# The end of block 3: GpSimd's last rstd, tile 15's residual, the token sums and the order of the late projections

## The chip, the cores and the metric

The kernel runs on one core of a Trainium2 chip. The metric is the device time of one execution in microseconds (us); the median of 3 runs is 129.31 us (128.94 to 129.53).

## The reference, cut to what matters

Two batches of 1024 tokens with 256 features pass through two layers. Each batch has its own expert, chosen by an index.

```
h = gelu(x @ Wi + bi)                      # 256 -> 1024
r = h @ Wo + bo + x                        # 1024 -> 256, residual
y = (r - mean(r)) * rsqrt(var(r) + 1e-12)
hs = y * gamma + beta                      # per expert
U_o, V_o = gram_schmidt(U), gram_schmidt(V)   # 256 x 32 each
basis = U_o @ V_o.T
pooled = hs.mean(over the tokens of a batch)
strength = sigmoid(relu(pooled @ w1.T + b1) @ w2.T + b2) * sigmoid(score)
response = ((hs @ basis) @ basis.T[:, :32]) @ resp_w.T + resp_b + safety_bias
out = hs + strength * response
```

So nothing of a batch's output can be finished before all its 1024 tokens are normalized and summed: the gate (`strength`) needs the mean over them.

## The kernel before, in words

The 2048 tokens are 16 tiles of 128 tokens (0 to 15), in 4 blocks of 4 tiles; blocks 0 and 1 are batch 0, blocks 2 and 3 batch 1. TensorE does every product with rounded operands (fp32r) split into a high and a low part: three products stand for one, hi x hi, hi x lo and lo x hi. For x the parts are `xT_hi` and `xT_lo`, 128 features by tokens, kept for two blocks at a time.

Every engine has its instructions in an order written out by hand, with semaphores between the engines; an engine works strictly in that order, so an instruction that waits holds up all that stand behind it on its engine.

Per block TensorE computes eight units of the up projection (`up_unit`), ScalarE applies gelu, VectorE takes the low part. The down projection of blocks 0 to 2 is made transposed (`down_half`). In block 3 it is made tile by tile (`down_tile`, L1011): a product with `bo_sta` and `bo_mov` that puts the bias into the bank (L1026) and 24 products of 256 columns (L1030) into `dn[d % 2]`. Small pieces of other work are placed between these products by `beside(t, n)`.

For tile 14 and 15 the layer norm goes: `ln_sum` (L659) on VectorE adds the bank and x into `xr`; `ln_partial` (L663) makes the statistics and `ln_moments` (L667) the mean and variance; `ln_guard` (L680) adds epsilon; `ln_gamma` (L693) subtracts the mean and multiplies by gamma; `inv_std` (L366) on GpSimd raises the variance to the power -0.5, which gives rstd; `ln_beta` (L702) on VectorE multiplies by rstd and adds beta. For tile 15 the result goes to `hs_last`.

The response of a group of tokens goes through: transposes of hs (`hs_transposes`, `last_transposes`), their copy out of the bank by ScalarE (`th_evac`, which also gives the sums over the tokens), the projection `project(j)` on TensorE, its high part on ScalarE (`proj_hi(j)`), its low part on VectorE (`proj_rest(j)`), then `response(j)` on TensorE. The projection pieces are, in the order j = 0 to 5: block 0, block 1, tiles 12 and 13, block 2, tile 14, tile 15. The responses j = 0 to 8 are for tiles 0-1, 2-3, 4-5, 6-7, 12-13, 8-9, 10-11, 14, 15.

A response is finished in one of two ways: `final(j)` on VectorE (L723), or for j = 1, 3 and 6 a pair: `scale_final(m)` on ScalarE (L493) multiplies by strength and `add_final(m)` on GpSimd (L370) adds hs. SP stores each in the order of j, but for j = 6, which ScalarE's queue stores (L580).

The gate of batch 1 needs the sums over the tokens of tiles 8 to 15. ScalarE's copies give those up to tile 14. GpSimd adds these and beta's part into `SUM_REST` (L399 to L401), in the program between `add_final(1)` and the last `inv_std`. Tile 15's sum is made by TensorE from the gamma product and rstd (`last_sums`, L1188) and copied by VectorE into `SUM_LAST` (L904). `gate_hidden(1, False)` and `gate_hidden(1, True)` (L1198) are the first gate matmul over both parts, `gate_relu` ScalarE's ReLU, `gate_out` (L1217) the second matmul, `gate_tanh` the sigmoid by tanh, `gate_strength` (L716) the strength.

Of the kernel before, what the change touches and what calls it, by code (L numbers as in the profile page):

```python
# [5 lines left out]
P = 128  # L6
# [10 lines left out]
GH = 64  # L17
# [23 lines left out]
def cond_seq_kernel(nc, x, itok, score, Wi, bi, Wo, bo, gamma, beta, U, V, safety_bias,  # L41
# [8 lines left out]
    with ExitStack() as ctx:  # L50
# [41 lines left out]
        rstd = sb("rstd", [P, NT])  # L92
        idx = sb("idx", [1, B], I32)
        ident = sb("ident", [P, P])
        below = sb("below", [P, P])
        half_neg = sb("half_neg", [P, TB])
        half_pos = sb("half_pos", [P, 1])
# [228 lines left out]
        @block.gpsimd  # L326
        def _(pool):
            g = nc.gpsimd
            count = {}

            def finish(ins, done=pool_seq, n=1):


                count[done.name] = count.get(done.name, 0) + n
                ins.then_inc(done, n)
                pool.wait_ge(done, count[done.name])


            finish(g.memset(ident[:], 0.0))
            finish(g.affine_select(out=ident[:], in_=ident[:], compare_op=ALU.not_equal, fill=1.0, base=0,  # L340
                                   pattern=[[-1, P]], channel_multiplier=1), consts)
            finish(g.memset(below[:], 1.0))
            finish(g.affine_select(out=below[:], in_=below[:], compare_op=ALU.is_gt, fill=0.0, base=0,
                                   pattern=[[-1, P]], channel_multiplier=1), consts)
            finish(g.memset(half_pos[:], 0.5))
            finish(g.memset(ones[:], 1.0))
            finish(g.memset(half_neg[:], -0.5))
            finish(g.memset(neg_two[:], -2.0))
            finish(g.memset(bias_raw[:], 0.0), consts)
            finish(g.memset(bo_mov[:].bitcast(F32), 0.0))  # L350
            finish(g.memset(bo_sta[:].bitcast(F32), 0.0), consts)

            def gs_factor(i):

                pool.wait_ge(row_done, i + 1)
                d = gs_row[:, i % 2, i:i + 1]
                last = i == R - 1
                finish(g.tensor_tensor(gs_n[:, i:i + 1], d, half_pos[0:2 * R, :], ALU.pow),  # L358
                       norms_in if last else pool_seq)
                if last:  # L360
                    return
                finish(g.tensor_tensor(gs_ne[:, i:i + 1], gs_n[:, i:i + 1], gs_guard[:, i:i + 1], ALU.add))  # L362
                finish(g.tensor_tensor(gs_p[:, i:i + 1], gs_ne[:, i:i + 1], neg_two[0:2 * R, :], ALU.pow))  # L363
                finish(g.tensor_tensor(gs_k[:, i:i + 1], gs_p[:, i:i + 1], gs[:, i:i + 1], ALU.mult), f_done)  # L364

            def inv_std(d, n):  # L366
                pool.wait_ge(stat_done, d + n)
                finish(g.tensor_tensor(rstd[:, d:d + n], ve[:, d:d + n], half_neg[:, 0:n], ALU.pow), rstd_done, n)  # L368

            def add_final(m):  # L370

                d = RESP_ORDER[POOL_PAIRS[m]][0]
                pool.wait_ge(fin_act, m + 1)
                finish(g.tensor_tensor(xr[:, d:d + 2, :], scaled[:, m % 2, :, :], xr[:, d:d + 2, :], ALU.add), fin_pool)  # L374

            def gs_next(blk, phase, n):

                i = gs_at.get((blk, phase, n), R)
                if i + 1 < R:
                    gs_factor(i + 1)  # L380

            gs_factor(0)
            gs_next(0, "start", 0)
            for blk in range(NB):
                for it in range(NI):
                    gs_next(blk, "up", it)
                gs_next(blk, "turn", 0)
                for t in range(TB):
                    if blk >= 1 and t == RSTD_AT[blk]:
                        inv_std((blk - 1) * TB, TB)  # L390
                    gs_next(blk, "down", t)
            for d in range(CB * TB, NT):
                if d == NT - 1:
                    add_final(0)
                    add_final(1)
                    pool.wait_ge(th_out, KH * NB + KH)
                    pool.wait_ge(sum_act, 1)
                    rest = hs_sum[:, SUM_REST, :]
                    finish(g.tensor_tensor(rest, hs_sum[:, BPS, :], hs_sum[:, SUM_BETA, :], ALU.add))  # L399
                    finish(g.tensor_tensor(rest, rest, hs_sum[:, BPS + 1, :], ALU.add))  # L400
                    finish(g.tensor_tensor(rest, rest, hs_sum[:, BPS + 2, :], ALU.add), sum_pool)  # L401
                inv_std(d, 1)
            add_final(2)

        @block.scalar
        def _(act):
# [161 lines left out]
            proj_hi(2)  # L568
            th_evac(NB)
            proj_hi(3)  # L570
            proj_hi(4)
            gate_relu(1)
            gate_tanh(1)
            th_evac(NB + 1)

            scale_final(2)
            proj_hi(5)
            d = RESP_ORDER[POOL_PAIRS[2]][0]
# [4 lines left out]
        def _(dve):  # L583
# [50 lines left out]
            def bo_split():  # L634

                dve.wait_ge(bo_in, 16)
                dve.wait_ge(consts, 4)
                v.tensor_copy(bo_sta[0:2, :], bo_sgn[:].to_broadcast([2, P]))
                link(v.tensor_copy(bo_hi2[:], bo2[:]))
                v.scalar_tensor_tensor(out=bo_mov[0:2, :], in0=bo2[:], scalar=ident[0:2, 1:2],  # L640
                                       in1=bo_hi2[:].bitcast(F32), op0=ALU.mult, op1=ALU.subtract,
                                       reverse1=True).then_inc(bo_done, 1)
# [16 lines left out]
                    v.tensor_tensor(xr[:, d, :], rows, xr[:, d, :], ALU.add).then_inc(r_done, 1)  # L659

            def ln_partial(d):
                dve.wait_ge(r_done, d + 1)
                v.bn_stats(bn6[:, d, :], xr[:, d, :]).then_inc(bn_done, 1)  # L663

            def ln_moments(d):
                dve.wait_ge(bn_done, d - ACT_STATS + 1)
# [16 lines left out]
            def ln_gamma(d):  # L683

                if d % TPS == 0:
                    dve.wait_ge(rows_in[d // TPS], 32)
                if d < ACT_STATS:
                    dve.wait_ge(sq_done, d + 1)
                    mu, center = neg_mu[:, d:d + 1], ALU.add
                else:  # L690
                    dve.wait_ge(mv_done, d - ACT_STATS + 1)
                    mu, center = mv[:, d, 0:1], ALU.subtract
                v.scalar_tensor_tensor(out=xr[:, d, :], in0=xr[:, d, :], scalar=mu,  # L693
                                       in1=gb[:, d // TPS, 0, :], op0=center, op1=ALU.mult)\
                 .then_inc(y_done, 1)

# [196 lines left out]
            ln_beta(NT - 2)  # L893
            final(2)

            ln_sum(NT - 1)
            ln_partial(NT - 1)
            ln_moments(NT - 1)
            ln_scale(NT - 1)
# [1 line left out]
            proj_rest(2)  # L901
            ln_beta(NT - 1)
            dve.wait_ge(sum_pe, 1)
            v.tensor_copy(hs_sum[:, SUM_LAST, :], tp[1][:, 0:KH]).then_inc(sum_dve, 1)  # L904
            proj_rest(3)
            proj_rest(4)
            gate_strength(1)
            final(4)
            final(5)
            proj_rest(5)  # L910
            final(7)
# [3 lines left out]
        def _(pe):  # L915
# [95 lines left out]
            def down_tile(d):  # L1011
# [10 lines left out]
                else:  # L1022
                    order = [(k, part) for k in range(NI) for part in parts]
                if d == CB * TB:
                    pe.wait_ge(bo_done, 1)
                nc.tensor.matmul(dn[d % 2][:, 0:H], bo_sta[:], bo_mov[:], start=True, stop=False)  # L1026
                for n, (k, (h, w)) in enumerate(order):
                    if t == 0:
                        pe.wait_ge(hlo_done if h is h_lo else gelu_done, blk * NI + k + 1)
# [86 lines left out]
            def beside(t, n):  # L1116
# [23 lines left out]
                    nc.tensor.matmul(misc[0:96, 0:H], vtv[:].rearrange("p j r -> p (j r)"), ur[:],  # L1140
                                     start=True, stop=True).then_inc(alg_pe, 1)
                if (t, n) == (0, 10):
                    gate_hidden(0, False)
                    gate_hidden(0, True)
                if (t, n) == (0, 20):
                    gate_out(0)
                if (t, n) == (2, 1):
# [47 lines left out]
                                            rstd[:, NT - 1:NT], start=True, stop=True)  # L1195
                last.then_inc(sum_pe, 1)

            def gate_hidden(b, last_part):  # L1198

                parts = ((0, 1), (SUM_REST, SUM_LAST))[b]  # L1200
                if b == 0:
                    pe.wait_ge(gate_dve, 1)
                    pe.wait_ge(hlo_done, CB * NI + NI - 2)
                    pe.wait_ge(th_out, KH * BPS)
                elif last_part:
                    pe.wait_ge(sum_dve, 1)
                else:
                    pe.wait_ge(sum_pool, 1)
                    pe.wait_ge(fin_act, 2)
                for k in range(KH):  # L1210
                    last = nc.tensor.matmul(misc[0:GH, 4:5], w1T[:, k, :], hs_sum[:, parts[last_part], k:k + 1],  # L1211
                                            start=(not last_part and k == 0),
                                            stop=(last_part and k == KH - 1))
                if last_part:
                    last.then_inc(z_done, 1)

            def gate_out(b):  # L1217
                pe.wait_ge(g_act, 2 * b + 1)
# [3 lines left out]
            def response(j):  # L1222
# [12 lines left out]
                elif j == 4:  # L1235
                    pe.wait_ge(fin_dve, 2)
                elif j == 5:
                    pe.wait_ge(r_done, NT)
                elif j == 6:
                    pe.wait_ge(sum_dve, 1)  # L1240
                for t in range(n):
# [29 lines left out]
                    for t in range(TB):  # L1271
                        down_tile(blk * TB + t)
            project(3)
            project(4)
            gate_hidden(1, False)
            last_sums()
            response(4)
            gate_hidden(1, True)
            last_transposes()
            gate_out(1)  # L1280
            response(5)
            response(6)
            response(7)
            project(5)
            response(8)


# [22 lines left out]
```

## Time and profile before

| | us |
|---|---|
| median of 3 runs | 129.31 |
| lowest, highest | 128.94, 129.53 |
| the profiled execution | 128.89 |
| its span | 127.2 |
| TensorE matmul busy | 120.1 (94%) |
| VectorE busy | 85.7 (67%) |
| ScalarE busy | 78.8 (62%) |
| GpSimd busy | 69.6 (55%) |

The span runs from the first to the last event of the core; the time of the execution is 1.7 more. PE is TensorE, DVE VectorE, ACT ScalarE, POOL GpSimd and SP the engine that issues most transfers. A busy matmul row is not TensorE at its peak, as the ends of matmuls are modelled and overlap.

### The profile page before, as it was taken

The numbers are of one execution on the slowest core, as the hardware profiler recorded it, in microseconds if no ns is written. First come the engines' busy times: TensorE is split into PE (matmuls) and PEld (weight loads), VectorE is DVE, ScalarE is ACT, GpSimd is POOL, SyncE is SP. The second block draws the span as 40 slices with busy tenths as digits, with TensorE's granted clock in tenths as the row PEclk, the third lists the DMA queues.
The fourth block names the chain that finished last, engine by engine and source line by source line (L and its number), as shares of the span: only waits on it lengthen the run. The fifth ranks groups of instructions, "written<-read, shape, count | busy, mean of one in ns | idle before, by whom it ended". The sixth has DMA issues, their size and how long they took to land.

```text
span 127.2 us, 2198 instructions
## 1 busy us (share of the span) xinstructions
PE 120.1 (94%) x638; PEld 98.7 (78%) x638; DVE 85.7 (67%) x281; ACT 78.8 (62%) x178; POOL 69.6 (55%) x153
## 2 busy tenths in 40 slices
PE   4979999999999999999999999999999999999860
PEld 4958888788888888888888888888899759795740
DVE  2376789654446976565699649187856689798580
ACT  4147998096868996729699940577997115426230
POOL 6156657265776557879566669654553031266130
PEclk9999999999999999999999999999999999999955
DMA  2779957994000000000000000000000000006245
GB/s 51 219 204 339 196 160 133 394 348 165 5 0 0 5 0 0 0 0 0 0 0 8 0 0 0 0 0 0 5 0 0 0 0 0 5 30 233 72 138 198
DMA packets 9732, 9.24 MB, mean 73 GB/s; under 512 B 1693, under 2 KB 9463, under 8 KB 9719
## 3 DMA queue, kind: packets, MB, share of 16 engines
q1 hardware_dynamic: 9174, 8.80, 23.6%
q10 hardware_dynamic: 544, 0.30, 0.8%
q8 instruction: 5, 0.08, 0.3%
q14 instruction: 9, 0.07, 0.1%
HBM read 7.00 MB, written 2.10 MB: 72 GB/s over the span
## 4 chain that ended last, share of the span: by engine, by line
PE 88%; DMA 3%; POOL 2%; SPq 2%; issue 1%; DVE 1%; ACT 1%; POOLq 0%; DVEq 0%
PE dn L1064 26%; PE up L1007 19%; PE dn L1030 9%; PE tp L1007 9%; PE misc L1007 4%; PE up L1182 4%; DMA wi_raw<-in_L_cond_Wi 3%; PE up L968 3%; PE tp L943 2%; PE dn L1082 2%; PE tp L928 2%; POOL xr L374 1%; PE misc L1211 1%; PE tp L1242 1%; PE up L1242 1%
## 5 line engine op out<-in xcount | busy, mean ns | idle before, releaser
L358 POOL TENSOR_TENSOR gs_n<-gs_row,half_pos 64x1 f32<-64x1 f32 x32 | 22.3, 697 | 26.9 <-DVE gs_row L617 26.7
L625 DVE SCALAR_TENSOR_TENSOR gs<-gs_row,gs_k,gs 64x32 f32<-64x32 f32 x31 | 7.5, 242 | 22.8 <-POOL gs_k L364 22.6
L363 POOL TENSOR_TENSOR gs_p<-gs_ne,neg_two 64x1 f32<-64x1 f32 x31 | 17.6, 569 | 2.4
L436 ACT ACTIVATE h_hi<-up,biT 128x512 fp32r<-128x512 f32 x20 | 14.0, 700 | 5.7 <-PE up L1007 3.4
L1064 PE MATMUL dn<-h_hi,wo_hi 128*128 128x512 f32 x48 | 15.9, 393 | 0.0
L1064 PE MATMUL dn<-h_hi,wo_lo 128*128 128x512 f32 x48 | 15.8, 393 | 0.0
L1064 PE MATMUL dn<-h_lo,wo_hi 128*128 128x512 f32 x48 | 15.6, 392 | 0.0
L646 DVE TENSOR_TENSOR h_lo<-up,h_hi 128x512 fp32r<-128x512 f32 x20 | 13.6, 679 | 2.2 <-ACT up L438 2.2
L1007 PE MATMUL up<-xT_hi,wi_hi 128*128 128x512 f32 x36 | 14.5, 402 | 0.0
L1007 PE MATMUL up<-xT_lo,wi_hi 128*128 128x512 f32 x36 | 14.0, 390 | 0.0
L438 ACT ACTIVATE up<-up,biT 128x512 f32<-128x512 f32 x20 | 13.3, 667 | 0.0
L368 POOL TENSOR_TENSOR rstd<-ve,half_neg 128x1 f32<-128x1 f32 (+1 forms) x7 | 5.6, 798 | 12.4 <-DVE ve L676 5.4
L362 POOL TENSOR_TENSOR gs_ne<-gs_n,gs_guard 64x1 f32<-64x1 f32 x31 | 9.8, 316 | 2.4
L1007 PE MATMUL up<-xT_hi,wi_lo 128*128 128x512 f32 x36 | 11.1, 390 | 0.0
L428 ACT ACTIVATE hsT<-tp 128x512 f32<-128x512 f32 (+2 forms) x10 | 4.8, 487 | 10.0 <-PE tp L943 10.0
L1064 PEld LDWEIGHTS dn<-h_hi,wo_hi 128*128 128x128 f32 x48 | 9.0, 188 | 1.8
L1064 PEld LDWEIGHTS dn<-h_hi,wo_lo 128*128 128x128 f32 x48 | 9.0, 188 | 1.7
L1064 PEld LDWEIGHTS dn<-h_lo,wo_hi 128*128 128x128 f32 x48 | 8.9, 188 | 1.8
L1030 PE MATMUL dn<-wo_hi,h_lo 128*128 128x256 f32 x32 | 8.7, 303 | 0.0
L1030 PE MATMUL dn<-wo_hi,h_hi 128*128 128x256 f32 x32 | 8.6, 299 | 0.0
L1030 PE MATMUL dn<-wo_lo,h_hi 128*128 128x256 f32 x32 | 8.6, 294 | 0.0
L364 POOL TENSOR_TENSOR gs_k<-gs_p,gs 64x1 f32<-64x1 f32 x31 | 7.1, 228 | 2.4
(188 smaller groups left out, 284.0 us busy)
## 6 DMA issues: line engine op xcount, KB each, us to landing
xr<-in_x SPq DMA_DIRECT2D x4, 512.0 KB, 8.4
wo_raw<-in_L_cond_Wo SPq DMA_DIRECT2D x2, 1024.0 KB, 8.1
out<-xr SPq DMA_DIRECT2D x6, 256.0 KB, 2.3
wi_raw<-in_L_cond_Wi SPq DMA_DIRECT2D x4, 256.0 KB, 3.6
wi_raw<-in_L_cond_Wi SPq DMA_DIRECT2D x1, 1024.0 KB, 6.3
gb<-in_L_cond_gamma SPq DMA_DIRECT2D x2, 128.0 KB, 4.8
gb<-in_L_cond_beta SPq DMA_DIRECT2D x2, 128.0 KB, 6.2
out<-xr ACTq DMA_DIRECT2D x1, 256.0 KB, 2.6
```

The lines of the kernel that those rows point to most:

```text
L358: finish(g.tensor_tensor(gs_n[:, i:i + 1], d, half_pos[0:2 * R, :], ALU.pow), norms_in if last else pool_seq)
L362: finish(g.tensor_tensor(gs_ne[:, i:i + 1], gs_n[:, i:i + 1], gs_guard[:, i:i + 1], ALU.add))
L363: finish(g.tensor_tensor(gs_p[:, i:i + 1], gs_ne[:, i:i + 1], neg_two[0:2 * R, :], ALU.pow))
L364: finish(g.tensor_tensor(gs_k[:, i:i + 1], gs_p[:, i:i + 1], gs[:, i:i + 1], ALU.mult), f_done)
L368: finish(g.tensor_tensor(rstd[:, d:d + n], ve[:, d:d + n], half_neg[:, 0:n], ALU.pow), rstd_done, n)
L436: nc.scalar.activation(h_hi[:, it, :], unit_bank[it][:], ACT.Gelu, bias=bias)\
L438: nc.scalar.activation(unit_bank[it][:], unit_bank[it][:], ACT.Gelu, bias=bias)\
L625: v.scalar_tensor_tensor(out=gs[:, cols], in0=gs_row[:, i % 2, cols], scalar=gs_k[:, i:i + 1], in1=gs[:, cols], op0=ALU.mult, op1=ALU.subt ...
L646: v.tensor_tensor(h_lo[:, u % NI, :], unit_bank[u % NI][:], h_hi[:, u % NI, :].bitcast(F32), ALU.subtract).then_inc(hlo_done, 1)
L1007: last = nc.tensor.matmul(unit_bank[it][:], w[:, b, k, cut], xs[:, s, k, :], start=(n == 0), stop=(n == len(order) - 1))
L1030: last = nc.tensor.matmul(dn[d % 2][:, 0:H], h[:, k, cut], w[:, b, k, :], start=False, stop=(n == len(order) - 1))
L1064: last = nc.tensor.matmul(dn[half][:], w[:, b, k, cut], h[:, k, :], start=(n == 0), stop=(n == len(order) - 1))
```

## The change

Four edits at the end of block 3, all in the hand-written order.

1. GpSimd. The first two small sums of `SUM_REST` no longer wait for tile 14's sums, only the third does. `add_final(1)` moves from ahead of the sums to behind the last `inv_std`.
2. Tile 15's x is added by TensorE: four more products in its bank, `xT_hi` and `xT_lo` against an identity `ident_r` (two halves of 128 features each). `ln_sum` of tile 15 is gone; its statistics and its gamma product read the bank. `ident_r` is copied by VectorE once, in block 2.
3. VectorE's copy of tile 15's sums is now an addition of `SUM_REST`; the first gate matmul of batch 1 takes one part, not two.
4. Order. On TensorE: `last_sums`, the gate matmul, `response(4)`, the last transposes, the second gate matmul, and then `project(4)`, `response(5)`, `response(6)`, `project(5)`, `response(7)`, `response(8)`. On ScalarE and VectorE the pieces of `project(4)` move behind the gate's.

```diff
@@ GpSimd
                 if d == NT - 1:
                     add_final(0)
-                    add_final(1)
-                    pool.wait_ge(th_out, KH * NB + KH)
+                    pool.wait_ge(th_out, KH * NB)
                     pool.wait_ge(sum_act, 1)
                     rest = hs_sum[:, SUM_REST, :]
                     finish(g.tensor_tensor(rest, hs_sum[:, BPS, :], hs_sum[:, SUM_BETA, :], ALU.add))
                     finish(g.tensor_tensor(rest, rest, hs_sum[:, BPS + 1, :], ALU.add))
+                    pool.wait_ge(th_out, KH * NB + KH)
                     finish(g.tensor_tensor(rest, rest, hs_sum[:, BPS + 2, :], ALU.add), sum_pool)
                 inv_std(d, 1)
+            add_final(1)
             add_final(2)
@@ ScalarE
             proj_hi(3)
-            proj_hi(4)
             gate_relu(1)
             gate_tanh(1)
             th_evac(NB + 1)
-
+            proj_hi(4)
             scale_final(2)
@@ VectorE
                 dve.wait_ge(consts, 4)
+                v.tensor_copy(ident_r[:], ident[:]).then_inc(bo_done, 1)
...
             def ln_partial(d):
-                dve.wait_ge(r_done, d + 1)
-                v.bn_stats(bn6[:, d, :], xr[:, d, :]).then_inc(bn_done, 1)
+                if d == NT - 1:
+                    dve.wait_ge(down_done, d + 1)
+                    v.bn_stats(bn6[:, d, :], dn[d % 2][:, 0:H]).then_inc(bn_done, 1)
+                else:
+                    dve.wait_ge(r_done, d + 1)
+                    v.bn_stats(bn6[:, d, :], xr[:, d, :]).then_inc(bn_done, 1)
...
-                v.scalar_tensor_tensor(out=xr[:, d, :], in0=xr[:, d, :], scalar=mu,
+                rows = dn[d % 2][:, 0:H] if d == NT - 1 else xr[:, d, :]
+                v.scalar_tensor_tensor(out=xr[:, d, :], in0=rows, scalar=mu,
                                        in1=gb[:, d // TPS, 0, :], op0=center, op1=ALU.mult)\
...
-            ln_sum(NT - 1)
             ln_partial(NT - 1)
             ln_moments(NT - 1)
             ln_scale(NT - 1)
 
             proj_rest(2)
             ln_beta(NT - 1)
             dve.wait_ge(sum_pe, 1)
-            v.tensor_copy(hs_sum[:, SUM_LAST, :], tp[1][:, 0:KH]).then_inc(sum_dve, 1)
+            dve.wait_ge(sum_pool, 1)
+            v.tensor_tensor(hs_sum[:, SUM_LAST, :], tp[1][:, 0:KH], hs_sum[:, SUM_REST, :], ALU.add)\
+             .then_inc(sum_dve, 1)
             proj_rest(3)
-            proj_rest(4)
             gate_strength(1)
             final(4)
+            proj_rest(4)
             final(5)
             proj_rest(5)
             final(7)
@@ TensorE, down_tile
                 if d == CB * TB:
-                    pe.wait_ge(bo_done, 1)
+                    pe.wait_ge(bo_done, 2)
                 nc.tensor.matmul(dn[d % 2][:, 0:H], bo_sta[:], bo_mov[:], start=True, stop=False)
+                if d == NT - 1:
+                    for xs in (xT_hi, xT_lo):
+                        for k in range(KH):
+                            nc.tensor.matmul(dn[d % 2][:, k * P:(k + 1) * P], xs[:, blk % 2, k, cut], ident_r[:],
+                                             start=False, stop=False)
@@ TensorE, the end (gate_hidden(1) now waits for sum_dve and takes SUM_LAST alone)
             project(3)
-            project(4)
-            gate_hidden(1, False)
             last_sums()
+            gate_hidden(1)
             response(4)
-            gate_hidden(1, True)
             last_transposes()
             gate_out(1)
+            project(4)
             response(5)
             response(6)
+            project(5)
             response(7)
-            project(5)
             response(8)
```

`response(5)`, which reuses tile 15's bank, waits for its gamma product (`y_done`) instead of its sum (`r_done`).

## Rows read from the trace of the kernel before

**Rows 1.** The page's chain that ended last, shares by engine.
```profile
PE 88%; DMA 3%; POOL 2%; SPq 2%; issue 1%; DVE 1%; ACT 1%; POOLq 0%; DVEq 0%
```
**Rows 2.** Instructions in time, 115 to 118.5: start us, length us, engine, line, operation.
```profile
115.33 1.27 POOL L374 TENSOR_TENSOR xr<-scaled,xr 128x512 f32<-128x512 f32 x1 [1.61 <-ACT scaled L501]
...
115.43 0.42 DVE L659 TENSOR_TENSOR xr<-dn,xr 128x256 f32<-128x256 f32 x1 [0.42 <-PE dn L1030]
...
115.89 0.43 DVE L663 BATCH_NORM_STATS2 bn<-xr 128x6 f32<-128x256 f32 x1
...
116.64 0.47 DVE L693 SCALAR_TENSOR_TENSOR xr<-xr,mv,gb 128x256 f32<-128x256 f32 x1
116.68 0.49 POOL L399 TENSOR_TENSOR hs_sum<-hs_sum 128x2 f32<-128x2 f32 x1
116.95 0.60 PE L1182 MATMUL dn<-hsT,urep 128*96 128x128 f32 x4
...
117.80 0.54 POOL L368 TENSOR_TENSOR rstd<-ve,half_neg 128x1 f32<-128x1 f32 x1
...
118.44 0.58 PE L1194 MATMUL tp<-rstd,xr 128*128 128x1 f32 x4 [0.28 <-issue]
118.44 0.48 DVE L705 SCALAR_TENSOR_TENSOR hs_last<-xr,rstd,gb 128x256 f32<-128x256 f32 x1 [0.87 <-POOL rstd L368]
```
**Rows 3.** Instructions in time, 119 to 121.3.
```profile
119.05 0.16 DVE L904 COPY hs_sum<-tp 128x2 f32<-128x2 f32 x1
...
119.29 0.39 PE L1211 MATMUL misc<-hs_sum,w1T 128*64 128x1 f32 x4
...
119.72 0.26 ACT L461 ACTIVATE h<-misc,b1c 64x1 f32<-64x1 f32 x1 [1.81 <-PE misc L1211]
...
120.03 0.38 PE L1219 MATMUL misc<-h,w2rep 64*128 64x1 f32 x2
...
120.34 0.50 PE L1242 MATMUL dn<-resp_rhs,proj 128*128 128x256 f32 x2
120.44 0.26 ACT L466 ACTIVATE act_t<-misc,b2h 128x1 f32<-128x1 f32 x1 [0.47 <-PE misc L1219]
...
121.05 0.75 DVE L728 SCALAR_TENSOR_TENSOR xr<-up,strength,xr 128x512 f32<-128x512 f32 x1
...
121.29 0.69 ACT L501 ACTIVATE scaled<-tp,strength 128x512 f32<-128x512 f32 x1 [0.31 <-PE tp L1242]
```
**Rows 4.** The chain in time, two late pieces: start us, length us, what.
```profile
121.47 0.87 PE up L1182 x4
...
123.62 0.48 DVE xr L728
```
**Rows 5.** Windows: stretch, busy us (instructions) of each engine, TensorE's clock, DMA share, GB/s.
```profile
118.00:118.50 0.50, 0.23 (x4) 0.17 (x3) 0.06 (x1) 0.00 (x0) 0.34 (x1) 1.00 0.61 203
120.50:120.75 0.25, 0.25 (x3) 0.25 (x4) 0.01 (x1) 0.25 (x2) 0.00 (x0) 0.96 0.00 0
122.60:126.10 3.50, 0.58 (x1) 0.29 (x1) 1.26 (x3) 0.03 (x1) 0.78 (x1) 0.50 0.90 301
```
**Rows 6.** DMA issues from 121 on: count, KB each, us to landing.
```profile
out<-xr SPq DMA_DIRECT2D x2, 128.0 KB, 2.7
```
**Rows 7.** The chain in time, eight transposes in block 3.
```profile
105.34 0.87 PE tp L943 x8
```
**Rows 8.** Instructions in time, 111.2 to 113.5.
```profile
111.28 0.47 DVE L693 SCALAR_TENSOR_TENSOR xr<-xr,mv,gb 128x256 f32<-128x256 f32 x1
...
111.50 0.65 POOL L368 TENSOR_TENSOR rstd<-ve,half_neg 128x1 f32<-128x1 f32 x1 [2.05 <-DVE ve L680]
...
112.45 1.27 POOL L374 TENSOR_TENSOR xr<-scaled,xr 128x512 f32<-128x512 f32 x1 [0.30 <-ACT scaled L501]
...
113.17 0.85 DVE L705 SCALAR_TENSOR_TENSOR xr<-xr,rstd,gb 128x256 f32<-128x256 f32 x1
```
**Rows 9.** All beta operations (L705): duration ns least, median, greatest.
```profile
L705 DVE SCALAR_TENSOR_TENSOR xr<-xr,rstd,gb x15: 466/471/847, 53.9 to 113.2; 128x256 f32<-128x256 f32 x15
```

More of the change, by code:

```diff
@@ L94, in cond_seq_kernel @@
         ident = sb("ident", [P, P])
+        ident_r = sb("ident_r", [P, P], F32R)
         below = sb("below", [P, P])
@@ L1142, in beside @@
                 if (t, n) == (0, 10):
-                    gate_hidden(0, False)
-                    gate_hidden(0, True)
+                    gate_hidden(0)
                 if (t, n) == (0, 20):
@@ L1196, in last_sums, with gate_hidden @@
                 last.then_inc(sum_pe, 1)
-            def gate_hidden(b, last_part):
-                parts = ((0, 1), (SUM_REST, SUM_LAST))[b]
+            def gate_hidden(b):
                 if b == 0:
@@ L1204, in gate_hidden @@
                     pe.wait_ge(th_out, KH * BPS)
-                elif last_part:
+                else:
                     pe.wait_ge(sum_dve, 1)
-                else:
-                    pe.wait_ge(sum_pool, 1)
                     pe.wait_ge(fin_act, 2)
[L1210 to L1215, printed above, removed]
+                parts = ((0, 1), (SUM_LAST,))[b]
+                for n, part in enumerate(parts):
+                    for k in range(KH):
+                        last = nc.tensor.matmul(misc[0:GH, 4:5], w1T[:, k, :], hs_sum[:, part, k:k + 1],
+                                                start=(n == 0 and k == 0),
+                                                stop=(n == len(parts) - 1 and k == KH - 1))
+                last.then_inc(z_done, 1)
             def gate_out(b):
@@ L1237, in response @@
                 elif j == 5:
-                    pe.wait_ge(r_done, NT)
+                    pe.wait_ge(y_done, NT)
                 elif j == 6:
```

## The prediction

> **What bounds the kernel now.** I read the page's chain first, then the time-ordered view of the last 12 us by engine, then clock and DMA in the same stretch. The chain is 88% TensorE [rows 1]: until the last tile of the down projection ends, TensorE is never idle, so what is added to it there is paid in full. Behind it comes a tail of short handovers. In [rows 2] tile 15 goes through VectorE (sum at 115.43, statistics at 115.89, gamma product at 116.64), but its rstd starts on GpSimd only at 117.80: GpSimd is in the pair addition of 115.33 until 116.60 and then in three small sums. VectorE's beta operation and TensorE's two-column sums both start at 118.44, 0.10 after that rstd. From there [rows 3] the gate runs: copy of the sums (119.05), gate matmul (119.29), ReLU (119.72), second matmul (120.03), tanh (120.44), and the first final of batch 1 (121.05). The last projection ends at 122.34 and the last final starts at 123.62, 1.28 later [rows 4]. TensorE's clock falls from full to its lower level (1.2 GHz) near 120.72: the quarter of a microsecond from 120.50 has a mean of 0.96, that is full for 92% of it and half after that [rows 5]. The DMA engines are 90% busy from 122.60 to 126.10 [rows 5], and a late store lands 2.7 after its issue [rows 6]: the end hangs on the last final and on a nearly full store stream.
>
> The sum is made against the profiled execution (128.89, span 127.2); the median of the runs is 129.31, so a difference is added to 129.31. In what follows, times are places in that span.
>
> **1. x of tile 15 by TensorE (added work on the path).** Four products of 128 columns join the tile. No row shows one of this kind (128 columns, rounded operands). Below, nothing. Nearest in shape: transposes against the identity, eight in 0.87, so 0.11 each [rows 7], 0.44 for four. Above: the last projection's passes take 0.22 at half clock [rows 4], 0.11 at full, and such a full-precision product takes two: 0.87 for four. I take **0.45**, and keep 0 to 0.87. Everything that follows the down projection begins 0.45 later. The Trainium skill, "TensorE: Matmul & The Clock Gate", section "LDWEIGHTS (loading the stationary operand)", gives the columns of the weights divided by 1.2 GHz for a load, 107 ns for 128; by that the four would cost 0.43, as the transposes do.
>
> The identity copy on VectorE in block 2 is one short operation while TensorE has half a stage of work queued; an end of nil, above it 0.2 (a VectorE copy of two columns takes 0.16 [rows 3]) if that cover were gone. I take nil.
>
> **2. VectorE's chain.** The sum of 115.43 goes: the statistics start in its place, 115.43 + 0.45 = 115.88. Reading the bank instead of SBUF I cost at nothing: of one kind of operation on 256 columns, the beta operation (SBUF) and the last final (bank) both take 0.48 [rows 2, 4]; bounds 0 and 0.1. The gamma product starts 0.75 after the statistics [rows 2], at 116.63.
>
> **3. rstd at once.** GpSimd now has only the three sums before it, of which the last waits for tile 14's transposes; they were evacuated well before tile 15's statistics. For tile 14, where GpSimd was free, the rstd started 0.22 after the gamma product and took 0.65 [rows 8]. So: start 116.85, end 117.50, against 118.34 now: 0.84 gained, after having paid the 0.45. TensorE, without the tile-14 projection that began at 116.95 [rows 2], is free at 117.40 and starts the two-column sums at 117.60. TensorE idles for 0.2 there and again until the gate matmul, a wait that response(4) and project(4) fill now.
>
> **4. What becomes late: the beta operation.** Behind rstd, GpSimd's next instruction is now the pair addition that used to be over. What it waits for from ScalarE is long there; GpSimd goes on 0.08 after its last operation (116.60 to 116.68 [rows 2]), so it starts at 117.58. VectorE's beta operation of tile 15 starts 0.10 behind the same rstd, at 117.60. The trace has this meeting once: the addition of 112.45 with the beta operation of 113.17, which took 0.85 and ended at 114.02, 1.57 after the addition's start [rows 8], while the median of these operations is 0.471 and 0.847 its maximum [rows 9]. Both read two SBUF operands. The reverse is there too: a sum of two columns on GpSimd took 0.49 beside the gamma product of 116.64, which had started 0.04 before it [rows 2], so whoever is first holds the other up. Here GpSimd is first by 0.02. I take the loss: beta ends at 117.58 + 1.57 = **119.15** instead of 118.08. In its cheapest form this costs nothing (VectorE is first), in its dearest 1.07. The Trainium skill says so as well, "GPSIMD Engine Reference", section "1. Specifications": GpSimd's SBUF interfaces are shared with VectorE, with contention for instructions with two SBUF inputs. By that rule and by the row, this speaks against putting the addition right behind rstd.
>
> **5. The gate.** The closing addition of the sums stands behind beta in VectorE's queue. It reads one bank operand and one SBUF operand like a final; price 0.16 as the copy [rows 3] (bounds 0.16 to 0.2). Ends 119.31; gate matmul at 119.35, against 119.29. The 0.84 gained at rstd is used up. TensorE's queue behind this wait holds response(4), the last transposes, the second gate matmul, project(4), responses 5 to 8: all of them wait. ReLU is 0.43 behind the gate matmul, the second matmul 0.31 behind that (120.09), but gate matmuls (0.39), response(4) (0.27, the gap between 119.02 and 119.29 which it fills [rows 2, 3]) and two transposes (0.22) lie before it, so I take 120.15: 0.12 later than now. Tanh 120.56, first final 121.17 (now 121.05).
>
> **6. Late projections.** project(4) comes 0.31 behind the second gate matmul, 120.46. At full clock it would take 0.43; the clock falls at 120.72 if it falls where it does now, so 0.26 at full and 0.34 at half: 121.06. Responses 5 and 6, 0.95 from start to the scaling behind them today (120.34 to 121.29 [rows 3]), put the scaling at 122.01 and leave TensorE at 121.92. project(5), 0.87: 122.79, against 122.34. The last final starts 1.28 later, 124.07: **0.45 later** than 123.62. ScalarE's tile-14 piece, moved behind the transposes' copy, and VectorE's, moved between the finals, are hidden by this wait; without it they cost about 0.25 (part B below).
>
> **7. Stores.** First store of the end 0.12 later, last one 0.45, ScalarE's pair some 0.7; same bytes, same landing of 2.7. The stream starts less dense and catches up: the end moves by 0.3 to 0.5. I take 0.4. The pair whose addition moved is stored at 118.9, an idle time of the DMA engines; it costs nothing, and SP's queue is free again before the next final.
>
> Sum: +0.45 (products), -0.46 (the step from the sum to the statistics), -0.94 (rstd 0.22 instead of 1.16 behind the gamma product), +0.11 (rstd takes 0.65 for 0.54) brings rstd 0.84 earlier; +1.07 (beta held up), the loss of response(4)'s cover and the fall of the clock over project(4) turn that into +0.4: **129.7**.
>
> **Rivals.**
> A, forecast: 45%, its own range 129.3 to 130.0.
> B, VectorE gets its read in first, or GpSimd's addition needs longer to begin reading: beta ends at 118.08, the closing sum starts 0.61 behind the two-column sums, 118.21, the gate matmul 0.24 behind it, 118.45; second matmul 119.3, first final 120.32 (0.73 earlier). project(4) 119.61 to 120.04 at full clock, the scaling near 120.9, its ScalarE successor at 121.6, VectorE's last rest at 121.9, last final at 122.86 (0.76 earlier). The second store of the end is only 0.5 earlier, because VectorE's tile-14 piece (0.24) now lies between the finals, and the stream that it starts is full; so -0.6, **128.7**. For it: the margin is 0.02 and GpSimd's times are rough. Against: GpSimd is ahead, and the row in which VectorE came first had it 0.04 ahead. 27%.
> C, as A, but the added products cost 0.87 like full-precision ones: +0.4, **130.1**. For it: the nearest rows with a real product at 128 columns. Against: all weights and operands are of the one-pass kind. 13%.
> D, slower, through the clock: in A, TensorE has almost nothing from 117.6 to 119.35 where it now has response(4) and project(4). If the clock falls by 119.3 instead of 120.72, response(4), the transposes, project(4) and the first of the next responses run at half: 0.27 + 0.22 + 0.26 more, less what was cold anyway, about 0.7: **130.4**. It decides once the fall comes before project(4)'s start. Against: now the clock is at 1.00 in a half microsecond with only 0.23 of matmuls [rows 5], and stays there for two more. 15%.
>
> **Numbers.** Likeliest 129.7. Range 128.6 to 130.4: B's centre and D's are just inside. A measurement of this kernel can tell about 0.5% from no change, that is below 128.66 or above 129.96. Faster: somewhat under half of B and a little for costs under my values, 0.20. Slower: D, most of C, a fifth of A, 0.34. The rest, 0.46, is within 0.5%.
>
> **What would show it.** Step 1: the four products in 0.4 to 0.5 of TensorE. Step 3: rstd of tile 15 starting near 116.85, ending before 117.6. Step 4: the beta operation of tile 15 over 1.2 long, beside a GpSimd addition that starts within 0.05 of it; if it takes 0.48, I am in B. Step 5: gate matmul near 119.35. Step 6: the clock's fall before or inside project(4), last final near 124.07. I am wrong if beta is not held up, or if the clock stays full beyond 121.5 so that project(5) costs 0.43.

## The result, and the profile after

| | median us | runs | ratio to the kernel before, 95% interval |
|---|---|---|---|
| before | 129.14 | 20 | |
| changed | 129.95 | 20 | 1.0052 (1.0034 to 1.0069) |

The change makes the kernel slower by 0.52%, some 0.67 us by that ratio; the two medians are 0.81 apart. Two executions of e4 below, 131.58 and 131.71, belong to a slower state and are left out of its ratio. The profiled execution of the changed kernel has a span of 128.33, that of the kernel before 127.18. The page's chain, which answers to [rows 1], now has VectorE in second place:

```profile
PE 90%; DVE 6%; issue 1%; POOL 0%; ACT 0%; POOLq 0%; DVEq 0%
```

The two profiled executions already differ in their position before they come to the end of block 3: the eight transposes there, 105.34 in [rows 7], start here at 105.95. The identity copy in block 2 isn't the reason, as e3 below has no such copy, began as slowly as this execution, and has them at 105.94. So a place of the trace after is compared with one before less 0.61. Chain in time, start, length, what:

```profile
105.95 0.87 PE tp L951 x8
...
110.69 0.39 PE dn L1038 x4
```

The four products for tile 15's x (L1038) take 0.39. The instructions of the changed kernel's trace that answer to [rows 2, 3]:

```profile
116.48 0.43 DVE L666 BATCH_NORM_STATS2 bn<-dn 128x6 f32<-128x256 f32 x1 [0.41 <-PE dn L1043]
...
117.23 0.47 DVE L700 SCALAR_TENSOR_TENSOR xr<-dn,mv,gb 128x256 f32<-128x256 f32 x1
117.46 0.54 POOL L369 TENSOR_TENSOR rstd<-ve,half_neg 128x1 f32<-128x1 f32 x1
...
118.08 1.26 POOL L375 TENSOR_TENSOR xr<-scaled,xr 128x512 f32<-128x512 f32 x1
118.19 1.43 DVE L712 SCALAR_TENSOR_TENSOR hs_last<-xr,rstd,gb 128x256 f32<-128x256 f32 x1
...
119.66 0.16 DVE L911 TENSOR_TENSOR hs_sum<-tp,hs_sum 128x2 f32<-128x2 f32 x1
...
119.87 0.39 PE L1222 MATMUL misc<-hs_sum,w1T 128*64 128x1 f32 x4 [1.19 <-DVE hs_sum L911]
...
120.85 0.38 PE L1229 MATMUL misc<-h,w2rep 64*128 64x1 f32 x2
```

rstd (L369) ends at 118.00, less 0.61 that is 117.39: 0.95 earlier than 118.34. Right behind it, at 118.08, GpSimd's pair addition starts, and tile 15's beta operation (L712), 0.11 later, takes 1.43 instead of 0.48. TensorE idles 1.19 for the closing addition behind it, and the gate matmul starts at 119.87, less 0.61 119.26. It was at 119.29: nothing of the 0.95 is left, and response(4), which used to stand before it, now stands behind it. Here is the end, on VectorE and its neighbours:

```profile
121.87 0.75 DVE L735 SCALAR_TENSOR_TENSOR xr<-up,strength,xr 128x512 f32<-128x512 f32 x1
...
122.65 0.29 DVE L720 TENSOR_TENSOR proj<-dn,proj 32x128 fp32r<-32x128 f32 x1
...
122.97 0.75 DVE L735 SCALAR_TENSOR_TENSOR xr<-dn,strength,xr 128x512 f32<-128x512 f32 x1
...
123.76 0.29 DVE L720 TENSOR_TENSOR proj<-up,proj 32x128 fp32r<-32x128 f32 x1
124.08 0.48 DVE L735 SCALAR_TENSOR_TENSOR xr<-dn,strength,xr 128x256 f32<-128x256 f32 x1
124.10 0.39 PE L1252 MATMUL tp<-resp_rhs,proj 128*128 128x256 f32 x1 [0.71 <-DVE proj L720]
...
124.52 0.48 DVE L735 SCALAR_TENSOR_TENSOR xr<-tp,strength,hs_last 128x256 f32<-128x256 f32 x1
```

The first final starts 0.21 later than before (121.87 - 0.61 against 121.05), the last 0.29 later (123.91 against 123.62). Between the first two finals now stands tile 14's VectorE piece (122.65). Window of the changed kernel, columns as in [rows 5]:

```profile
121.80:122.60 0.80, 0.80 (x9) 0.73 (x7) 0.77 (x2) 0.52 (x3) 0.00 (x0) 1.00 0.00 0
```

TensorE's clock is still full there, where I had it at half. Both engines are busy nearly all of the 0.80, so this line alone doesn't say which of them leads. The waits do: TensorE's last response (124.10) had to wait 0.71 for VectorE's last piece. In this execution the row of finals goes by VectorE.

The end of the span is another matter. Three windows of the changed kernel's stores, and one of the kernel before:

```profile
123.55:124.30 0.75, 0.20 (x1) 0.19 (x1) 0.69 (x3) 0.00 (x0) 0.75 (x1) 1.00 0.96 328
124.35:124.65 0.30, 0.14 (x1) 0.00 (x0) 0.30 (x2) 0.00 (x0) 0.10 (x1) 1.00 0.10 27
124.70:127.00 2.30, 0.00 (x0) 0.00 (x0) 0.31 (x1) 0.00 (x0) 0.00 (x0) 0.79 1.00 334
```

```profile
122.80:125.90 3.10, 0.58 (x1) 0.29 (x1) 1.12 (x3) 0.00 (x0) 0.58 (x1) 0.50 0.99 330
```

Before the change the DMA engines are full from the first final's store on. In the changed kernel there is a hole of some 0.3 between the first store and the second, where tile 14's VectorE piece holds up the second final, and behind it they are full again. The first final comes 0.21 later and the end stands another 0.33 further from it: together the 0.54 by which the aligned end is later (22.38 against 21.84 behind the transposes).

### The profile page after: what moved, and what is told of

The parts are those of the page before. It is cut to its first block, busy times and chain, and to the rows that moved or that the text cites. A ratio compares the mean times of both kernels' runs of the same rounds, so it can differ in the third digit from the quotient of the medians.

```text
span 128.3 us, 2199 instructions
## 1 busy us (share of the span) xinstructions
PE 120.5 (94%) x638; PEld 99.0 (77%) x638; DVE 87.0 (68%) x281; ACT 79.0 (62%) x178; POOL 69.3 (54%) x153
## 4 chain that ended last, share of the span: by engine, by line
PE 90%; DVE 6%; issue 1%; POOL 0%; ACT 0%; POOLq 0%; DVEq 0%
PE dn L1077 26%; PE up L1015 19%; PE dn L1043 10%; PE tp L1015 8%; PE misc L1015 4%; PE up L1194 3%; PE up L928 3%; PE tp L936 3%; PE up L976 3%; PE tp L951 3%; PE dn L1095 2%; DVE xr L735 2%; DVE hs_last L712 1%; PE misc L1222 1%; PE up L1252 1%
## 5 line engine op out<-in xcount | busy, mean ns | idle before, releaser
L369 POOL TENSOR_TENSOR rstd<-ve,half_neg 128x1 f32<-128x1 f32 (+1 forms) x7 | 5.6, 799 | 12.4 <-DVE ve L682 5.4
L712 DVE SCALAR_TENSOR_TENSOR xr<-xr,rstd,gb 128x256 f32<-128x256 f32 x15 | 7.2, 528 | 1.1 <-POOL rstd L369 1.1
```

The source lines that it names most:

```text
L712: v.scalar_tensor_tensor(out=o, in0=xr[:, d, :], scalar=rstd[:, d:d + 1], in1=gb[:, d // TPS, 1, :], op0=ALU.mult, op1=ALU.add)\
```

## The experiments

To compare traces, each line of the table takes the start of the eight transposes in block 3 as zero. "End" is the end of the span. All columns but the last are of one profiled execution; the last compares many executions with those of the kernel before in the same session, so it isn't the ratio of two numbers of this document.

| kernel | gate matmul | first final | last final | end | first final to end | ratio to before, interval |
|---|---|---|---|---|---|---|
| before | 13.95 | 15.71 | 18.28 | 21.84 | 6.13 | |
| changed | 13.92 | 15.92 | 18.57 | 22.38 | 6.46 | 1.0052 (1.0034 to 1.0069) |
| e1 addition behind beta | 12.98 | 14.99 | 17.64 | 21.43 | 6.44 | 0.9943 (0.9917 to 0.9969) |
| e2 beta's row in a bank | 12.98 | 14.97 | 17.63 | 21.42 | 6.45 | 0.9950 (0.9924 to 0.9975) |
| e3 GpSimd's order alone | 14.06 | 15.82 | 18.22 | 21.97 | 6.15 | 1.0001 (0.9970 to 1.0032) |
| e4 VectorE adds x | 14.05 | 16.05 | 19.00 | 22.44 | 6.39 | 1.0056 (1.0024 to 1.0088) |
| e5 project(4) as before | 13.24 | 15.23 | 17.43 | 21.36 | 6.13 | 0.9962 (0.9934 to 0.9991) |
| e6 project(4) in the gap | 13.17 | 15.18 | 17.38 | 21.31 | 6.13 | 0.9970 (0.9940 to 1.0000) |
| e7 GpSimd's order, addition behind | 13.34 | 15.10 | 17.31 | 21.23 | 6.13 | 0.9960 (0.9932 to 0.9988) |
| e8 as e6, VectorE adds x | 13.31 | 15.30 | 17.51 | 21.43 | 6.13 | 0.9977 (0.9950 to 1.0004) |
| e9 second gate matmul first | 13.17 | 14.94 | 17.15 | 21.08 | 6.14 | 0.9967 (0.9942 to 0.9993) |
| e10 addition in halves | 13.38 | 15.37 | 18.02 | 21.83 | 6.46 | 1.0009 (0.9985 to 1.0033) |

The column before the last falls into two groups. Where tile 14's VectorE piece stands ahead of the finals, the end comes 6.13 to 6.15 after the first final; where it stands between the first two (changed, e1, e2, e4, e10), 6.39 to 6.46. From the last final to the end it is anything between 3.44 (e4) and 3.93 (e5, e6, e9). So in these twelve traces the end goes with the first final and the hole behind it, and not with the last final.

**e1, the addition behind beta.** On the changed kernel:

```diff
                 inv_std(d, 1)
+            pool.wait_ge(hs_done, NT)
             add_final(1)
             add_final(2)
```

> The changed kernel, but GpSimd's pair addition behind the last rstd waits until tile 15's beta operation is done. Theory (the addition holds the beta operation up): beta of tile 15 takes 0.48 instead of 1.43, the gate matmul comes about 1.0 earlier, and the time falls 0.6 to 0.9 below the changed kernel, to some 0.3 to 0.6 under the kernel before. Rival 1 (the beta operation is long because it reads behind a bank user or TensorE, not because of GpSimd): beta stays over 1.2 and the time stays. Rival 2 (the tail is bound by the stores or by VectorE's finals anyway): beta shortens, the time moves under 0.3.

Time order of this kernel:

```profile
117.44 0.54 POOL L369 TENSOR_TENSOR rstd<-ve,half_neg 128x1 f32<-128x1 f32 x1
...
118.17 0.48 DVE L713 SCALAR_TENSOR_TENSOR hs_last<-xr,rstd,gb 128x256 f32<-128x256 f32 x1
...
118.70 0.16 DVE L912 TENSOR_TENSOR hs_sum<-tp,hs_sum 128x2 f32<-128x2 f32 x1
118.79 1.27 POOL L375 TENSOR_TENSOR xr<-scaled,xr 128x512 f32<-128x512 f32 x1 [0.81 <-POOL rstd L369]
...
118.92 0.39 PE L1223 MATMUL misc<-hs_sum,w1T 128*64 128x1 f32 x4 [0.25 <-DVE hs_sum L912]
```

With the addition away, beta takes 0.48 and the gate matmul comes 0.94 earlier than in the changed kernel. The ratio goes from 1.0052 to 0.9943: one wait more, 1.1% faster. The medians (129.95 and 128.74) are 1.21 us apart, the aligned ends 0.95. The addition itself starts 0.71 later than in the changed kernel (118.79 and 118.08), and that costs nothing.

**e2, beta's row in a bank.** The addition stays where the change put it, and only where VectorE reads from is different:

```diff
             ln_beta(NT - 2)
+            v.tensor_copy(dn[0][:, H:2 * H], gb[:, B - 1, 1, :]).then_inc(row_bank, 1)
             final(2)
...
-                                       in1=gb[:, d // TPS, 1, :], op0=ALU.mult, op1=ALU.add)\
+                                       in1=dn[0][:, H:2 * H] if d == NT - 1 else gb[:, d // TPS, 1, :],
+                                       op0=ALU.mult, op1=ALU.add)\
```

> The changed kernel, but the beta row of tile 15's beta operation lies in a bank (a copy of 256 columns by VectorE while it idles ahead of tile 15's statistics), so that the operation has one SBUF tensor operand instead of two; GpSimd's addition stays right behind rstd and beside it. Theory (what collides is VectorE's second SBUF operand): beta takes about 0.5 although it overlaps the addition, and the time is as with the addition moved behind it. Rival (any VectorE work on SBUF slows beside a GpSimd addition of this size): beta stays between 0.85 and 1.5 and the time stays with the changed kernel.

```profile
117.85 1.26 POOL L376 TENSOR_TENSOR xr<-scaled,xr 128x512 f32<-128x512 f32 x1
...
117.97 0.48 DVE L715 SCALAR_TENSOR_TENSOR hs_last<-xr,rstd,dn 128x256 f32<-128x256 f32 x1
```

Both run side by side from 117.97 and neither is longer: GpSimd's 1.26 is its usual length, beta's 0.48 too. So the cause is not that GpSimd works on SBUF, nor that beta waits for something else, but the second SBUF tensor operand of the VectorE instruction. This is what the Trainium skill says ("GPSIMD Engine Reference", section "1. Specifications": contention with DVE instructions "in a 2-port perf mode or with two SBUF inputs"), and the runs put the price to it: 0.95 here.

**e10, the addition in two halves.** On the changed kernel:

```diff
+                if m == 1:
+                    finish(g.tensor_tensor(xr[:, d, :], scaled[:, m % 2, 0, :], xr[:, d, :], ALU.add))
+                    finish(g.tensor_tensor(xr[:, d + 1, :], scaled[:, m % 2, 1, :], xr[:, d + 1, :], ALU.add), fin_pool)
```

> The changed kernel, with the pair addition behind rstd cut into two instructions of 256 columns. Theory (whoever reads first holds the other up for the length of its instruction): beta of tile 15 waits for the first half only and takes 0.8 to 0.95 instead of 1.43, unless GpSimd's second half gets in before it; gate matmul 0.5 to 0.6 earlier, time 0.4 to 0.6 under the changed kernel, about the kernel before. Rival (they share by turns, element by element, as long as both have work): beta stays at 1.2 to 1.5.

```profile
117.99 0.72 POOL L376 TENSOR_TENSOR xr<-scaled,xr 128x256 f32<-128x256 f32 x1
...
118.10 0.89 DVE L716 SCALAR_TENSOR_TENSOR hs_last<-xr,rstd,gb 128x256 f32<-128x256 f32 x1
118.79 0.79 POOL L377 TENSOR_TENSOR xr<-scaled,xr 128x256 f32<-128x256 f32 x1
```

Beta ends 0.28 after the first half (118.99 against 118.71), as it ended 0.28 after the whole addition in the changed kernel (119.62 against 119.34). It waits until the instruction in front lets go and then needs the same rest; the second half, which starts 0.08 behind the first, finds VectorE there and takes 0.79 instead of 0.72. So the one that is first holds the other up for its instruction, not by turns. GpSimd's whole addition fits this as well: it takes 1.26 in the changed kernel and 1.27 in e3, as it does with no such operation beside it. The ratio is 1.0009, 0.4% under the changed kernel and two fifths of the way to e1.

**e3, GpSimd's order alone,** on the kernel before:

```diff
                     add_final(0)
-                    add_final(1)
-                    pool.wait_ge(th_out, KH * NB + KH)
+                    pool.wait_ge(th_out, KH * NB)
...
+                    pool.wait_ge(th_out, KH * NB + KH)
                     finish(g.tensor_tensor(rest, rest, hs_sum[:, BPS + 2, :], ALU.add), sum_pool)
                 inv_std(d, 1)
+            add_final(1)
             add_final(2)
```

> The kernel before with the GpSimd edits alone (small sums early, rstd at once, pair addition behind it). Theory: rstd of tile 15 ends 0.9 earlier, the beta operation beside the addition takes 1.4 to 1.6 and ends within 0.2 of where it ended before (118.92), so the gate matmul and the time are unchanged within 0.2: the edit is worth nothing by itself. Rival (the collision needs the rest of the change): beta at 0.48, gate 0.6 to 0.9 earlier, time 0.5 or more under the kernel before.

```profile
118.20 1.27 POOL L374 TENSOR_TENSOR xr<-scaled,xr 128x512 f32<-128x512 f32 x1
118.22 1.53 DVE L706 SCALAR_TENSOR_TENSOR hs_last<-xr,rstd,gb 128x256 f32<-128x256 f32 x1
```

With a lead of only 0.02 GpSimd is first here as well, and beta is 1.53 long. Ratio 1.0001: the edit alone brings the same collision and nothing else.

**e7, the same with the addition behind beta** (e3 with `pool.wait_ge(hs_done, NT)` ahead of `add_final(1)`):

> The kernel before with GpSimd's order alone (small sums early, rstd at once) and the pair addition waiting behind tile 15's beta operation. Theory: beta takes 0.48, the copy of the sums comes 0.61 behind the two-column sums, the gate matmul 0.7 earlier than with the collision; 0.5 to 0.7 under the kernel before, so this one edit is nearly all that the whole change can give. Rival (the products, the closed sums and the order are needed for the gain): less than 0.2 under the kernel before.

Ratio 0.9960: with GpSimd's order and one wait, none of the products, closed sums and moved projections, the kernel is as fast as e1 within the intervals. Its aligned end is 0.20 ahead of e1's though its first final is 0.11 behind, as it has no hole between the stores.

**e4, VectorE adds x** (the changed kernel without the four products, `ln_sum(NT - 1)` back):

> The changed kernel with tile 15's x added by VectorE again and without the four products. Theory: TensorE ends the down projection 0.39 earlier, VectorE's chain is 0.46 longer, so rstd and the gate come 0.05 to 0.1 later and the time is within 0.2 of the changed kernel: part 2 is worth nothing either way. Rival (the products are what made it slower, as TensorE is 90% of the chain): 0.3 to 0.4 faster than the changed kernel.

Ratio 1.0056 against 1.0052. The last final is later by 0.43 in its trace, more than the gate's 0.13. The clock of that execution fell before the last projection, as in the kernel before, and in the changed kernel's only behind all of TensorE's work: project(5) takes 1.05 with its overlap, where it took 0.60. Its chain in time shows TensorE in front of the last final:

```profile
122.09 0.87 PE up L1186 x4
...
123.63 0.59 PE tp L1244
...
124.25 0.48 DVE xr L731
```

Even so the end is only 0.06 later than in the changed kernel, behind a first final that is 0.13 later. **e8** asks the same without the collision, on e6:

> As the kernel with project(4) in the gap, but tile 15's x added by VectorE and no products for it. Theory: TensorE 0.39 earlier, VectorE 0.46 longer, so within 0.15 of it. Rival (without the collision TensorE's chain decides): 0.3 faster; or rival (VectorE's chain decides and TensorE has slack): 0.4 slower.

0.9977 against 0.9970, first final and end both 0.12 later in the trace: the products and the sum are worth the same within the measurement.

**e5, project(4) at its old place,** on e1, with tile 14's ScalarE and VectorE pieces ahead of the gate's again:

```diff
             project(3)
+            project(4)
             last_sums()
             gate_hidden(1)
             response(4)
             last_transposes()
             gate_out(1)
-            project(4)
             response(5)
```

> The kernel with the addition behind beta, and tile 14's projection and its ScalarE and VectorE pieces at their places of the kernel before (project(4) ahead of the two-column sums). Theory: project(4) pushes the two-column sums and the gate by some 0.3 (TensorE is busy to 118.41 instead of 117.98), while VectorE's piece (0.32 with its gap) leaves the row of finals, which bounds the end: the two cancel, same time within 0.15. Rival (the gate ahead of the projections is what pays): 0.3 or more slower.

The gate matmul is 0.26 later than in e1, the last final 0.21 earlier, and the ratios (0.9962, 0.9943) can't be told apart. The finals of tiles 12-13 and 8-9, 1.10 apart in e1, follow each other in 0.66 here: the first is 0.24 later, the hole behind it is gone, and the aligned end is 0.07 earlier.

**e6, project(4) in the gap** behind `last_sums()`, otherwise as e5:

> As the kernel with the addition behind beta, but project(4) between the two-column sums and the gate matmul, where TensorE idles 0.25, and its VectorE piece ahead of the finals. Theory: the gate matmul comes 0.1 to 0.2 later, the row of finals on VectorE is 0.32 shorter and project(4) no longer stands before response(5): last final 0.2 to 0.4 earlier, time 0.2 to 0.4 lower. Rival (the stores' stream bounds the end): last final earlier, time unchanged within 0.1.

Last final 0.26 earlier than in e1, the end 0.12. The expected 0.2 to 0.4 of time is not there: 0.9970 is not under e1's 0.9943, with intervals that overlap. The traces show why: the first final is 0.19 later, which takes most of the 0.31 that the closed hole gives. By the trace it is nearly the rival's case, a last final earlier and an end almost unmoved; a gain of 0.12 is too small to see in the times.

**e9, the second gate matmul first,** on e6:

```diff
             response(4)
-            last_transposes()
             gate_out(1)
+            last_transposes()
```

> As the kernel with project(4) in the gap, with the second gate matmul ahead of tile 15's transposes. Theory: today it stands behind response(4) and the transposes and starts 0.99 after the gate matmul, where the ReLU would let it start 0.74 after; so strength and the finals come 0.25 earlier. As the stores took back 0.3 to 0.4 of the last final's gain so far (last final to end of span 3.58 in the kernel before, 3.9 here), I expect only 0.05 to 0.2 of it in the time. Rival (stores do not bound): the full 0.25.

The second gate matmul starts 0.75 behind the first (119.21 and 118.46) instead of 0.99. First final, last final and end are 0.24, 0.23 and 0.23 earlier, so in the traces the full step arrives. The expectation had the stores take most of it back, because the last final stands further from the end than in the kernel before (3.93, against 3.55 by the spans with two decimals). That is no loss: with the first final the whole stream of stores moves. The ratio is 0.9967 against 0.9970: no gain that can be measured, as the intervals reach 0.3 us or more to each side.

## Why the prediction was right, and where it was not

The forecast was +0.4 and 129.7; measured were +0.67 by the ratio and a median of 129.95. The main mechanism, steps 1 to 5, came as written. The last part, from the first final to the end, did not: that its size came out near is luck, as told under 6 and 7.

1. The products: 0.39 for an estimate of 0.45. The nearest row, the transposes, was the right one.
2. VectorE's chain from the bank: statistics 0.43, gamma 0.47, as from SBUF. Right.
3. rstd: it starts 0.98 behind the statistics (0.97 forecast), and takes 0.54, not 0.65. It ends at 117.39 in the old trace's places, forecast 117.50.
4. The beta operation: end 1.54 behind the addition's start, forecast 1.57. This step made the forecast, and e1, e2 and e10 show it: away with the addition, with the second SBUF operand, or with half of the addition, and it goes or halves. Rival B was this mechanism's absence, and e1 gives what it would have been: 0.57% under the kernel before, 0.74 us of 129.5, and 0.41 by the aligned ends; I had written 0.6.
5. The gate: 119.26 for 119.35, the second matmul 120.24 for 120.15, the first final 121.26 for 121.17. Right within 0.1. The terms named for the second matmul (0.39, 0.27 and 0.22 behind 119.35) add up to 120.23, though, and not to the 120.15 that was taken; the measured 120.24 agrees with the sum.
6. This step failed for the profiled execution. I let the clock fall over project(4), and TensorE's row of responses set the last final, +0.45. The clock was full until the end of the projections, project(5) took 0.60 with its overlap, and that was one of my own signs of being wrong. The last final came +0.29 later, set by VectorE: "ScalarE's tile-14 piece ... and VectorE's, moved between the finals, are hidden by this wait". They are not hidden: the piece takes 0.29 with a gap at both sides, and the second final starts 1.10 behind the first, 0.67 before. In e5 and e6 it is out of the row, and the last final is 0.21 and 0.26 earlier than in e1. Where the clock does fall early, as in e4's trace, the path of step 6 is there: project(5) takes 0.87 and the last final stands 1.29 behind it, 0.72 later than in the kernel before.
7. The stores: forecast 0.3 to 0.5 later at the end, 0.54 by the aligned traces. The number is near, but the path was wrong: the forecast took the end from the last final. By the table it goes with the first final, which came 0.21 later (forecast 0.12), and with the hole that the piece of step 6 opens in the stream of stores, 0.33. In rival B I had seen this ("the stream that it starts is full", with the piece between the finals); in A I took it as hidden.

Rival C, full-precision cost of the products, is refuted by the 0.39. Rival D needed an early fall of the clock, while TensorE idles 1.19 before the gate matmul; in the profiled execution the clock did not fall there, and none of the 20 runs has a mean clock under 0.974.

How much of the 0.67 is measured where: 0.54 in the two aligned traces. The rest, 0.13, is within the interval of the ratio, and stays unexplained. Executions of like mean clock (last section) are 0.47 and 0.62 apart, in different sessions.

## What to carry to other kernels

Ahead of moving work onto GpSimd's free time, look what VectorE does in that stretch: an instruction of VectorE with two SBUF tensor operands waits for the whole GpSimd instruction in front of it, and the reverse (here a GpSimd sum of 0.20 that took 0.49 behind the gamma product, [rows 2]). It is cheapest to put the long GpSimd instruction behind the short critical one with a wait (e1, e7); a bank operand does as well (e2).

A freed wait is worth what the next engine in the row makes of it. Here one edit of four (rstd ahead of the addition) carried all the gain that can be measured (e7), and the place of the addition behind it took it; measure such edits alone.

Where the stores of the end fill the DMA engines, look at when the stream starts and whether it has a hole, not at the last instruction: a small piece between the first two finals cost some 0.3 here, while a last final 2.57 or 2.20 behind the first (before, e6) left the same 6.13 to the end.

## What the runs showed of the hardware that was not expected

A collision's price depends on who is ahead by how little. In e3 GpSimd led by 0.02 and VectorE lost 1.05. The kernel's other beta operation shows the sliding: tile 14's started 0.72 behind an addition before the change and took 0.85 [rows 8], and started 0.30 behind it afterwards and took 1.25. The sum is near the same, 1.57 and 1.55 from the addition's start.

```profile
113.50 1.27 POOL L375 TENSOR_TENSOR xr<-scaled,xr 128x512 f32<-128x512 f32 x1 [0.71 <-ACT scaled L503]
113.80 1.25 DVE L712 SCALAR_TENSOR_TENSOR xr<-xr,rstd,gb 128x256 f32<-128x256 f32 x1
```

Executions of one kernel differ in their last microseconds by the granted clock, and in their first by the length of the same TensorE instructions (the clock reads 1.00 there in both profiles). Of 20 runs of the changed kernel, the six with a mean clock of 0.974 to 0.976 took 129.31 on average, the thirteen at 0.990 and over took 130.09. In the profiled execution before, the first 18 TensorE instructions took 3.73, in the one after 4.21 for the same 18, and the clock fell near 120.7 there and after 126 here. This is not the change's doing alone: of 93 executions of the kernel before, run beside the experiments, the 30 with a mean clock under 0.978 took 128.84 on average and the 50 over 0.987 took 129.47. So the lower mean, which comes from the end, goes with the shorter executions. But the kernel has a part in how early the clock falls: of 84 executions of the seven kernels whose beta operation is not held up (e1, e2, e5 to e9) none has a mean under 0.983. The profiled execution of e9 began like the one before (18 instructions in 3.74, the transposes at 105.29), and its clock was still at 1.00 from 121 to 124. What in these kernels keeps it up was not tested. So a place in two traces should be compared from a common instruction, not from the start of the span; my step 6 had read one execution's clock as the kernel's.
